# The last 32 recurrence steps in halves of 128 features, their five output operations on VectorE

## The chip, the cores and the metric

One core of one Trainium2 chip runs the kernel. The metric is device time in microseconds of the whole program, the median of several executions. All data are float32.

## The reference, cut to what matters

`x` has 8192 rows of 256 features. A graph-attention layer over an 8192 x 8192 mask is added to `x`; then an LSTM runs over the normalised rows and its output is added with a prefix and a suffix term:

```python
x = x + gnn(layernorm(x), adj)
x_proj = einsum('btd,gd->btg', layernorm(x), W_ih) + b_ih + b_hh
def step((h, c), xp):
    gates = xp + h @ W_hh.T
    i, f, g, o = split(gates, 4)
    c = sigmoid(f) * c + sigmoid(i) * tanh(g)
    h = sigmoid(o) * tanh(c)
logits = lstm_out @ W_lin.T + b_lin          # two per row
w = argmax(logits) * lstm_out                 # 0 or lstm_out
inc = cumsum(w);  prefix = inc - w;  suffix = inc[-1] - inc
x = x + 2.0 * lstm_out + prefix * fw_att + suffix * bw_att
```

Sigmoids are computed as tanh of half the argument, with the factors folded into the weights.

## The kernel before, in words

The 8192 rows stand as 128 partitions of 64 rows each: partition k holds rows 64k to 64k+63, and the LSTM runs for all 128 partitions at once, one row of each partition per step. A partition's start state is got by first running the recurrence over 32 rows ahead of it; the kernel then checks that the states met. The long part of the program does the attention tiles and, beside them, steps of the recurrence. The part that is changed comes after it: the block of 32 steps (`WARM = 32`, lines 1046 to 1201), in which nothing but the recurrence runs. Its steps are a first one, a loop of seven passes over four steps (`steps`, line 1033), and three more. After it come a check of the states (lines 1205 to 1226), and the last block (lines 1353 to 1383), which adds the totals over partitions and stores the output.

One step r of this block, each engine in its own written order, tied by semaphores:

- TensorE (`body`, line 1096): `h_part` (L1086) multiplies the transposed state with `whh`, in three column ranges (512, 256 and 256 wide), each with two contraction halves of 128, onto what `x_part` put there. Then `x_part(r+1)` (L1078) puts the next step's input projection into the other set of three PSUM banks by a product with the identity. Then it waits for the new `h`, transposes its two halves into one bank (L1103), and computes the two logits of the step before (`logits`, L1093). Then the next `h_part` waits for the copied transpose.
- ScalarE (line 1115): tanh of the three ranges (L1119), tanh of the cell (L1121), and the copy of the transposed state out of PSUM (L1123).
- VectorE (line 1139): `w1b` = (f part) x cell (L1142), `xn` = (i part) x (g part) (L1145), the cell `c2` (L1148), `h` (L1156), then `pick` for the step before (L1132, L1134, L1136): which logit is larger, and the running sum `S2`.
- GpSimd (line 1181), for the step before: x1 + h (L1189), S x fb0 (L1190), their sum (L1195), the new S x fb1 (L1197), and the difference, which is the output row (L1200). It starts when `pick` of its step is done, and the semaphore `last_out` tells VectorE's next `pick` and the loads that it has ended.
- SyncE (line 1052): loads the projections and `x1` of a step four steps ahead, and one row of stored bases.

Of the kernel before, what the change touches and what calls it, by code (L numbers as in the profile page):

```python
# [28 lines left out]
ALU = mybir.AluOpType  # L29
# [3 lines left out]
P = 128  # L33
# [15 lines left out]
def adj_ffn_kernel(nc, x, adj, w_gnn, a_pair, w_ih_t, w_hh_t, b_ih, b_hh, w_lin_t, b_lin, fw, bw, out):  # L49
# [19 lines left out]
    with ExitStack() as ctx:  # L69
# [6 lines left out]
        def sem(name):  # L76
            return ctx.enter_context(nc.semaphore(name))
# [945 lines left out]
        last_added = sem("last_added")  # L1023
# [3 lines left out]
        banks = [ps_g + ps_o[0:1], ps_t + ps_o[1:2]]  # L1027
# [18 lines left out]
        with nc.Block() as block:  # L1046
# [22 lines left out]
            def _(pe):  # L1069
                def x_part(r, s):  # L1070

                    u = s % 2
                    pe.wait_ge(xp_back[s], loads(r, s))
                    if not isinstance(r, int) or r >= 2:

                        pe.wait_ge(gates_tanh, 3 * r - 3)
                    for bank, (lo, hi) in zip(banks[u], parts):
                        last = nc.tensor.matmul(bank[:, 0:hi - lo], ident[:, :], xp_slot[s][:, lo:hi], start=True, stop=False)  # L1078
                    last.then_inc(x_part_mm, 1)

                def h_part(r, u, first):
                    if not first:
                        pe.wait_ge(last_hT, r)
                    for bank, (lo, hi) in zip(banks[u], parts):
                        for k in range(KD):
                            last = nc.tensor.matmul(bank[:, 0:hi - lo], hT_slot[1 - u][:, k, :], whh[:, k, lo:hi], start=False, stop=k == KD - 1)  # L1086
                        last.then_inc(gates_mm, 1)
# [8 lines left out]
                def body(r, s, first, final):  # L1096
# [4 lines left out]
                    pe.wait_ge(last_h, r + 1)  # L1101
                    for k in range(KD):
                        last = nc.tensor.transpose(ps_h[:, k * P:(k + 1) * P], h_slot[u][:, k * P:(k + 1) * P], ident[:, :])  # L1103
                    last.then_inc(last_hT_mm, 1)
# [5 lines left out]
                pe.wait_ge(last_hT, WARM)  # L1110
# [3 lines left out]
            def _(act):  # L1114
                def body(r, s, first, final):
# [4 lines left out]
                    act.wait_ge(last_cell, 3 * r + 3)  # L1120
                    nc.scalar.activation(w1[:, :], c2[:, :], ACT.Tanh, scale=0.5).then_inc(last_cell_tanh, 1)  # L1121
                    act.wait_ge(last_hT_mm, r + 1)
                    nc.scalar.copy(hT_slot[u][:, :, :].rearrange("p k q -> p (k q)"), ps_h[:, 0:D]).then_inc(last_hT, 1)  # L1123
# [3 lines left out]
            def _(dve):  # L1127
# [10 lines left out]

                def body(r, s, first, final):
# [7 lines left out]
                    dve.wait_ge(last_cell, 3 * r + 2)  # L1147
                    v.scalar_tensor_tensor(out=c2[:, :], in0=w1b[:, :], scalar=0.5, in1=xn[:, :],  # L1148
                                           op0=ALU.mult, op1=ALU.add).then_inc(last_cell, 1)
                    if not first:  # L1150

                        dve.wait_ge(last_added, r)
                        hold(dve)

                    dve.wait_ge(last_cell_tanh, r + 1)
                    v.scalar_tensor_tensor(out=h_slot[u], in0=xp[:, 3 * D:G4], scalar=1.0, in1=w1[:, :],  # L1156
                                           op0=ALU.add, op1=ALU.mult).then_inc(last_h, 1)
                    if not first:

                        dve.wait_ge(last_out, r)  # L1160
                        hold(dve)
                        pick(r - 1, 1 - u)
                steps(dve, body)
                dve.wait_ge(last_out, WARM)
                hold(dve)
                pick(WARM - 1, 1)

            @block.gpsimd
            def _(pool):

                pool.sem_inc(last_pick, 3)
                pool.sem_inc(last_out, 1)
                pool.sem_inc(last_added, 1)
# [6 lines left out]

                def body(r, s, first, final):
                    u = s % 2

                    base_of = wh[:, bass.ds(r + OFF, 1), 0:D].rearrange("k o d -> k (o d)")
                    pool.wait_ge(x1_back[s], loads(r, s))
                    hold(pool)
                    pool.wait_ge(last_pick, 3 * r + 6)
                    hold(pool)
                    nc.gpsimd.tensor_tensor(base_of, x1_slot[s], h_slot[u], ALU.add).then_inc(last_added, 1)  # L1189
                    nc.gpsimd.tensor_tensor(w3[:, :], S2[:, u, :], fb[:, 0, :], ALU.mult).then_inc(last_part, 1)  # L1190
                    pool.wait_ge(last_added, r + 2)
                    hold(pool)
                    pool.wait_ge(last_part, 3 * r + 1)
                    hold(pool)
                    nc.gpsimd.tensor_tensor(base_of, base_of, w3[:, :], ALU.add).then_inc(last_part, 1)  # L1195
                    pool.wait_ge(last_part, 3 * r + 2)
                    nc.gpsimd.tensor_tensor(w3[:, :], S2[:, 1 - u, :], fb[:, 1, :], ALU.mult).then_inc(last_part, 1)  # L1197
                    pool.wait_ge(last_part, 3 * r + 3)
                    hold(pool)
                    nc.gpsimd.tensor_tensor(base_of, base_of, w3[:, :], ALU.subtract).then_inc(last_out, 1)  # L1200
                steps(pool, body)


# [202 lines left out]
```

## Time and profile before

| | us |
|---|---|
| median of 3 executions | 2761.62 (2757.67 to 2763.15) |
| profiled execution, device time | 2755.08 |
| its span, first to last instruction | 2753.4 |
| from the block's first instruction of the 32 steps to the check | 2490.2 to 2715.5 |

| engine | busy us | share of the span |
|---|---|---|
| PE (TensorE) | 2589.6 | 94% |
| DVE (VectorE) | 2337.6 | 85% |
| ACT (ScalarE) | 2094.9 | 76% |
| POOL (GpSimd) | 428.5 | 16% |

PEld is TensorE's loading of weights, which overlaps its products. The shares are means over a long part with attention tiles and a short one of 225 us with the 32 steps; the change lies in the short one alone, so the timeline there is what counts. In a timeline row the columns are the start, the length, the engine, the line and operation, the tensors, how many instructions were merged, and in brackets how long the engine had been idle and what ended it. A matmul's end is modelled.

### The profile page before, as it was taken

The numbers are of one execution on the slowest core, as the hardware profiler recorded it, in microseconds if no ns is written. First come the engines' busy times: TensorE is split into PE (matmuls) and PEld (weight loads), VectorE is DVE, ScalarE is ACT, GpSimd is POOL, SyncE is SP. The second block draws the span as 40 slices with busy tenths as digits, with TensorE's granted clock in tenths as the row PEclk, the third lists the DMA queues.
The fourth block names the chain that finished last, engine by engine and source line by source line (L and its number), as shares of the span: only waits on it lengthen the run. The fifth ranks groups of instructions, "written<-read, shape, count | busy, mean of one in ns | idle before, by whom it ended". The sixth has DMA issues, their size and how long they took to land. (4 is left out here: it accounts for less than half of the span.)

```text
span 2753.4 us, 40400 instructions
## 1 busy us (share of the span) xinstructions
PE 2589.6 (94%) x10904; PEld 1989.2 (72%) x10904; DVE 2337.6 (85%) x3392; ACT 2094.9 (76%) x3107; POOL 428.5 (16%) x634
## 2 busy tenths in 40 slices
PE   4769999999999999999999999999999999987993
PEld 3557777777777777777877777777777777755661
DVE  4589999999999999999999999999999999943444
ACT  2578888888888888888888888888888888832330
POOL 3400000000000000000111111111111111213552
PEclk9989999999999999999999999999999999999996
DMA  9135555555555555555555555555665555512334
GB/s 260 45 84 145 145 142 137 135 138 138 138 137 139 138 140 145 141 141 145 145 150 138 133 136 135 135 148 141 149 149 139 134 135 134 135 63 78 122 114 138
DMA packets 106915, 370.58 MB, mean 135 GB/s; under 512 B 24448, under 2 KB 57728, under 8 KB 73984
## 3 DMA queue, kind: packets, MB, share of 16 engines
q1 hardware_dynamic: 91104, 320.09, 48.3%
q0 software_dynamic: 13824, 46.15, 4.4%
q10 hardware_dynamic: 1952, 3.94, 0.5%
q8 instruction: 14, 0.23, 0.0%
q14 instruction: 21, 0.17, 0.0%
HBM read 315.49 MB, written 54.59 MB: 134 GB/s over the span
## 5 line engine op out<-in xcount | busy, mean ns | idle before, releaser
L934 PE MATMUL ps_o<-wh,turnd 128*128 128x257 f32 x8192 | 1848.4, 381 | 16.0 <-DVE turnd L776 16.0
L934 PEld LDWEIGHTS ps_o<-wh,turnd 128*128 128x128 f32 x8192 | 1535.9, 190 | 288.8 <-issue 50.0
L637 ACT ACTIVATE ex<-raw,small 128x512 f32<-128x512 f32 x1024 | 677.3, 709 | 165.9 <-DVE small L762 165.9
L641 ACT ACTIVATE raw<-raw,small 128x512 f32<-128x512 f32 x1024 | 676.2, 708 | 0.0
L739 DVE CUSTOM_DVE_ANT_0 raw<-t_sb,raw 128x2048 f32<-128x2048 f32 x256 | 583.5, 2280 | 90.0 <-ACT raw L627 83.3
L769 DVE TENSOR_TENSOR raw<-ex,raw 128x1024 f32<-128x1024 f32 x512 | 612.4, 1211 | 33.1 <-ACT raw L641 30.0
L627 ACT ACTIVATE raw<-raw,small 128x2048 f32<-128x2048 f32 x256 | 504.3, 1994 | 169.9 <-DMA raw<-adj 156.9
L776 DVE STREAM_TRANSPOSE turnd<-raw 128x2048 f32<-128x2048 f32 x256 | 590.0, 2305 | 3.3 <-PE ps_o L934 0.7
L955 PE MATMUL ps_g<-wih,xnT 128*128 128x512 f32 x512 | 233.4, 599 | 0.7 <-ACT xnT L652 0.6
L964 PE MATMUL ps_g<-whh,hT 128*128 128x512 f32 x512 | 230.2, 592 | 1.2 <-ACT xp L659 1.2
L539 POOL TENSOR_TENSOR small<-small 128x1 f32<-128x1 f32 x64 | 44.2, 691 | 866.1 <-DVE small L818 866.1
L955 PEld LDWEIGHTS ps_g<-wih,xnT 128*128 128x128 f32 x512 | 97.9, 192 | 98.6 <-issue 93.5
L964 PEld LDWEIGHTS ps_g<-whh,hT 128*128 128x128 f32 x512 | 96.9, 189 | 97.8 <-issue 91.9
L547 POOL DMA_DIRECT2D xp_dram<-xp x64 | 34.4, 538 | 683.5 <-ACT xp L659 683.5
L1142 DVE SCALAR_TENSOR_TENSOR w1b<-xp,c 128x256 f32<-128x256 f32 x32 | 13.6, 426 | 69.0 <-ACT xp L1119 69.0
L564 POOL TENSOR_TENSOR base<-x,h 128x256 f32<-128x256 f32 x31 | 22.7, 732 | 314.4 <-DVE w1b L802 314.4
L663 ACT ACTIVATE gates<-ps_g 128x1024 f32<-128x1024 f32 x64 | 64.1, 1002 | 9.6 <-PE ps_g L964 9.6
L397 PE MATMUL ps_o<-turnd,raw 128*128 128x258 f32 x256 | 70.9, 401 | 0.0
L659 ACT COPY xp<-ps_g 128x1024 f32<-128x1024 f32 x64 | 63.6, 993 | 6.9 <-PE ps_g L955 6.9
L388 PE MATMUL ps_t<-ident,raw 128*128 128x128 f32 x128 | 25.6, 284 | 41.3 <-DVE raw L315 41.3
L315 DVE TENSOR_SCALAR raw<-wh,raw 128x256 f32 (+1 forms) x64 | 28.3, 444 | 36.7 <-PE ps_t L388 32.8
L1119 ACT ACTIVATE xp<-ps_g 128x512 f32<-128x512 f32 (+1 forms) x32 | 15.7, 491 | 51.4 <-PE ps_g L1086 51.4
(172 smaller groups left out, 1811.9 us busy)
## 6 DMA issues: line engine op xcount, KB each, us to landing
raw<-adj SPq DMA_DIRECT2D x1024, 256.0 KB, 8.7
xp_dram<-xp POOLq DMA_DIRECT2D x64, 512.0 KB, 2.9
raw<-xp_dram SPq DMA_DIRECT2D x32, 512.0 KB, 3.5
wh<-x SPq DMA_DIRECT2D x32, 256.0 KB, 10.5
x_in<-x SPq DMA_DIRECT2D x64, 128.0 KB, 6.9
x_dram<-x POOLq DMA_DIRECT2D x64, 128.0 KB, 2.5
out<-wh SPq DMA_DIRECT2D x8, 1024.0 KB, 7.8
base_dram<-base POOLq DMA_DIRECT2D x32, 128.0 KB, 4.4
```

Source lines behind the costliest of these rows:

```text
L397: last = nc.tensor.matmul(ps_o[u][:, 0:WX], hnT[:, u, k, :], w_sb[:, k, :], start=k == 0, stop=k == KD - 1)
L627: nc.scalar.activation(raw[:, u, g, :], raw[:, u, g, :], ACT.Relu, bias=BIG, scale=-1e38).then_inc(masked, 1)
L637: nc.scalar.activation(ex[:, h, g % 2, :], raw[:, u, g, c * W:(c + 1) * W], ACT.Exp, bias=BOUND1[u][:, g:g + 1], scale=1.0)
L641: last = nc.scalar.activation(piece, piece, ACT.Exp, bias=BOUND2[u][:, g:g + 1], scale=SLOPE)
L659: nc.scalar.copy(xp[:, :], ps_gg[:, :]).then_inc(in_ready, 1)
L663: nc.scalar.activation(gates[:, :], ps_gg[:, :], ACT.Tanh).then_inc(gate_act, 1)
L739: v.tensor_tensor_reduce(out=piece, in0=t_sb[:, :], in1=piece, scale=1.0, scalar=NONE_AT, op0=ALU.subtract, op1=ALU.max, accum_out=gm[:, u ...
L769: v.tensor_tensor(both, ex[:, h, :, :], both, ALU.max).then_inc(merged, 1)
L776: v.transpose(turnd[:, c % 2, :].rearrange("p (b g i) -> p g b i", g=SETS, i=R), quarter(u, c).rearrange("p g (b i) -> p g b i", i=R)).the ...
L934: last = nc.tensor.matmul(ps_o[u][:, 0:D + 1], turnd[:, c % 2, b * P:(b + 1) * P], wh[:, c * BQ + b, 0:D + 1], start=c == 0 and b == 0, st ...
L955: last = nc.tensor.matmul(ps_g[h], xnT[:, k, :], wih[:, k, h * HALF:(h + 1) * HALF], start=k == 0, stop=k == KD - 1)
L964: last = nc.tensor.matmul(ps_g[h], hT[:, k, :], whh[:, k, h * HALF:(h + 1) * HALF], start=False, stop=k == KD - 1, skip_group_check=True)
```

## The change

Cell, tanh of the cell, `h`, transposes and copy each become two instructions of 128 features. The two transposes go to two PSUM banks (`ps_h` and `ps_t[1]`), so the middle column range of both sets of banks shares `ps_t[0]`, and `x_part` waits for its tanh before it writes there. `h_part` waits for the first half of the state ahead of its first contraction half, and for the second ahead of its second. The five GpSimd operations of a step go to VectorE, into a function `output` that is called behind `h` and has `pick` in its middle; the semaphore `last_added` goes, and the wait of `pick` for `last_out` too.

```diff
-        banks = [ps_g + ps_o[0:1], ps_t + ps_o[1:2]]
+        banks = [[ps_g[0], ps_t[0], ps_o[0]], [ps_g[1], ps_t[0], ps_o[1]]]
+        turned_of = [ps_h, ps_t[1]]
...
-                    for bank, (lo, hi) in zip(banks[u], parts):
+                    for j, (bank, (lo, hi)) in enumerate(zip(banks[u], parts)):
+                        if j == 1 and not (isinstance(r, int) and r == 0):
+                            pe.wait_ge(gates_tanh, 3 * r - 1)
...
-                    if not first:
-                        pe.wait_ge(last_hT, r)
                     for bank, (lo, hi) in zip(banks[u], parts):
                         for k in range(KD):
+                            if not first and lo == 0:
+                                pe.wait_ge(last_hT, 2 * r - 1 + k)
...
-                    pe.wait_ge(last_h, r + 1)
-                    for k in range(KD):
-                        last = nc.tensor.transpose(ps_h[:, k * P:(k + 1) * P], h_slot[u][:, k * P:(k + 1) * P], ident[:, :])
-                    last.then_inc(last_hT_mm, 1)
+                    for k in range(KD):
+                        pe.wait_ge(last_h, 2 * r + (k + 1))
+                        nc.tensor.transpose(turned_of[k][:, 0:P], h_slot[u][:, k * P:(k + 1) * P], ident[:, :]).then_inc(last_hT_mm, 1)
...
-                    nc.scalar.activation(w1[:, :], c2[:, :], ACT.Tanh, scale=0.5).then_inc(last_cell_tanh, 1)
-                    act.wait_ge(last_hT_mm, r + 1)
-                    nc.scalar.copy(hT_slot[u][:, :, :].rearrange("p k q -> p (k q)"), ps_h[:, 0:D]).then_inc(last_hT, 1)
+                    for k in range(KD):
+                        act.wait_ge(last_cell, 4 * r + (k + 3))
+                        nc.scalar.activation(w1[:, k * P:(k + 1) * P], c2[:, k * P:(k + 1) * P], ACT.Tanh,
+                                             scale=0.5).then_inc(last_cell_tanh, 1)
+                    for k in range(KD):
+                        act.wait_ge(last_hT_mm, 2 * r + (k + 1))
+                        nc.scalar.copy(hT_slot[u][:, k, :], turned_of[k][:, 0:P]).then_inc(last_hT, 1)
...
+                def output(r, s):
+                    u = s % 2
+                    base_of = wh[:, bass.ds(r + OFF, 1), 0:D].rearrange("k o d -> k (o d)")
+                    dve.wait_ge(x1_back[s], loads(r, s))
+                    v.tensor_tensor(base_of, x1_slot[s], h_slot[u], ALU.add).then_inc(last_part, 1)
+                    v.tensor_tensor(w3[:, :], S2[:, u, :], fb[:, 0, :], ALU.mult).then_inc(last_part, 1)
+                    dve.wait_ge(last_part, 4 * r + 2)
+                    v.tensor_tensor(base_of, base_of, w3[:, :], ALU.add).then_inc(last_part, 1)
+                    pick(r, u)
+                    dve.wait_ge(last_pick, 3 * r + 6)
+                    v.tensor_tensor(w2[:, :], S2[:, 1 - u, :], fb[:, 1, :], ALU.mult).then_inc(last_part, 1)
+                    dve.wait_ge(last_part, 4 * r + 4)
+                    v.tensor_tensor(base_of, base_of, w2[:, :], ALU.subtract).then_inc(last_out, 1)
...
-                    v.scalar_tensor_tensor(out=c2[:, :], in0=w1b[:, :], scalar=0.5, in1=xn[:, :],
-                                           op0=ALU.mult, op1=ALU.add).then_inc(last_cell, 1)
+                    for k in range(KD):
+                        half = slice(k * P, (k + 1) * P)
+                        v.scalar_tensor_tensor(out=c2[:, half], in0=w1b[:, half], scalar=0.5, in1=xn[:, half],
+                                               op0=ALU.mult, op1=ALU.add).then_inc(last_cell, 1)
+                    for k in range(KD):
+                        half = slice(k * P, (k + 1) * P)
+                        dve.wait_ge(last_cell_tanh, 2 * r + (k + 1))
+                        v.scalar_tensor_tensor(out=h_slot[u][:, half], in0=xp[:, 3 * D + k * P:3 * D + (k + 1) * P], scalar=1.0,
+                                               in1=w1[:, half], op0=ALU.add, op1=ALU.mult).then_inc(last_h, 1)
                     if not first:
...
+                        output(r - 1, (s - 1) % BACK)
...
-                    nc.gpsimd.tensor_tensor(base_of, x1_slot[s], h_slot[u], ALU.add).then_inc(last_added, 1)
-                    nc.gpsimd.tensor_tensor(w3[:, :], S2[:, u, :], fb[:, 0, :], ALU.mult).then_inc(last_part, 1)
...
-                    nc.gpsimd.tensor_tensor(base_of, base_of, w3[:, :], ALU.add).then_inc(last_part, 1)
...
-                    nc.gpsimd.tensor_tensor(w3[:, :], S2[:, 1 - u, :], fb[:, 1, :], ALU.mult).then_inc(last_part, 1)
...
-                    nc.gpsimd.tensor_tensor(base_of, base_of, w3[:, :], ALU.subtract).then_inc(last_out, 1)
```

## Rows read from the trace of the kernel before

**Rows 1.** The page's first part: busy us of each engine, share, instructions.

```profile
PE 2589.6 (94%) x10904; PEld 1989.2 (72%) x10904; DVE 2337.6 (85%) x3392; ACT 2094.9 (76%) x3107; POOL 428.5 (16%) x634
```

**Rows 2.** Busy us (instructions) of PE, PEld, DVE, ACT, POOL by window; clock, DMA share, GB/s.

```profile
2508.61:2697.00 188.39, 176.65 (x683) 114.63 (x682) 93.38 (x200) 61.53 (x143) 104.69 (x143) 1.00 0.37 114
2700.97:2704.00 3.03, 1.06 (x5) 0.58 (x4) 2.29 (x4) 1.18 (x3) 2.43 (x3) 1.00 0.00 0
```

**Rows 3.** Timeline of step 1 of the 32: start us, length us, engine, line, operation.

```profile
2499.85 0.30 PEld L1086 LDWEIGHTS ps_t<-whh,xnT 128*128 128x128 f32 x2 [0.70 <-ACT xnT L1123]
...
2502.50 0.43 DVE L1142 SCALAR_TENSOR_TENSOR w1b<-xp,c 128x256 f32<-128x256 f32 x1 [3.67 <-ACT xp L1119]
...
2503.15 0.43 DVE L1145 SCALAR_TENSOR_TENSOR xn<-xp 128x256 f32<-128x256 f32 x1 [0.22 <-ACT xp L1119]
...
2503.40 1.45 PE L1078 MATMUL ps_g<-raw,ident 128*128 128x512 f32 x4
...
2503.61 0.42 DVE L1148 SCALAR_TENSOR_TENSOR c<-w1b,xn 128x256 f32<-128x256 f32 x1
...
2504.07 0.42 ACT L1121 ACTIVATE w<-c 128x256 f32<-128x256 f32 x1
...
2504.52 0.42 DVE L1156 SCALAR_TENSOR_TENSOR h<-xp,w 128x256 f32<-128x256 f32 x1 [0.48 <-ACT w L1121]
...
2505.12 0.38 PE L1103 MATMUL ps_h<-ident,h 128*128 128x128 f32 x2
2505.23 0.53 PEld L1093 LDWEIGHTS ps_x<-wl,xnT 128*128 128x128 f32 x4
...
2505.54 0.37 ACT L1123 COPY hT<-ps_h 128x256 f32<-128x256 f32 x1 [1.05 <-PE ps_h L1103]
2505.88 0.22 DVE L1132 TENSOR_SCALAR small<-ps_x,small 128x1 f32<-128x1 f32 x1 [0.94 <-PE ps_x L1093]
2505.96 0.30 PEld L1086 LDWEIGHTS ps_g<-whh,hT 128*128 128x128 f32 x2 [0.21 <-ACT hT L1123]
```

**Rows 4.** Timeline from step 31, the last, to the check of the states.

```profile
2700.97 0.43 DVE L1142 SCALAR_TENSOR_TENSOR w1b<-xp,c 128x256 f32<-128x256 f32 x1 [1.68 <-ACT xp L1119]
...
2702.29 0.83 DVE L1148 SCALAR_TENSOR_TENSOR c<-w1b,xn 128x256 f32<-128x256 f32 x1
...
2703.60 0.42 DVE L1156 SCALAR_TENSOR_TENSOR h<-xp,w 128x256 f32<-128x256 f32 x1 [0.48 <-ACT w L1121]
...
2704.90 0.22 DVE L1132 TENSOR_SCALAR small<-ps_x,small 128x1 f32<-128x1 f32 x1 [0.87 <-PE ps_x L1093]
...
2705.47 0.48 DVE L1136 SCALAR_TENSOR_TENSOR S<-turnd,small,S 128x256 f32<-128x256 f32 x1
...
2706.10 0.98 PE L1093 MATMUL ps_x<-wl,hT 128*128 128x2 f32 x4 [1.24 <-DVE S L1136]
...
2710.12 0.22 DVE L1132 TENSOR_SCALAR small<-ps_x,small 128x1 f32<-128x1 f32 x1 [4.17 <-POOL wh L1200]
...
2715.53 0.43 DVE L1209 TENSOR_TENSOR ends<-ends,h 128x256 f32<-128x256 f32 x1 [4.36 <-PEq L1046]
2715.88 0.42 DVE L1210 TENSOR_TENSOR ends<-ends,c 128x256 f32<-128x256 f32 x1
```

**Rows 5.** Groups by shape, mean ns of one before the second bar.

```profile
L761 DVE TENSOR_TENSOR small<-small 128x4 f32<-128x4 f32 x64 | 10.3, 162 | 2.2
L1374 DVE TENSOR_TENSOR w<-w,fb 128x256 f32<-128x256 f32 x1 | 0.4, 417 | 0.0
L1119 ACT ACTIVATE xp<-ps_g 128x512 f32<-128x512 f32 x16 | 9.6, 598 | 47.2 <-PE ps_g L1086 47.2
L1119 ACT ACTIVATE xp<-ps_o 128x256 f32<-128x256 f32 x32 | 12.3, 384 | 15.3 <-PE ps_o L1086 15.3
```

**Rows 6.** Instruction fetches of 2490 to 2716 us: queue, packets, MB, share of the DMA engines.

```profile
q8 instruction: 2, 0.03, 0.1%
```

**Rows 7.** The chain that ended last, in order of time: start us, us, what.

```profile
2726.89 2.20 DVEq L1353
```

More of the change, by code:

```diff
@@ L1022, in adj_ffn_kernel @@
         last_pick, last_part, last_out = sem("last_pick"), sem("last_part"), sem("last_out")
-        last_added = sem("last_added")
         bases_back, tables = sem("bases_back"), sem("tables")
         parts = [(0, 2 * D), (2 * D, 3 * D), (3 * D, G4)]
-        banks = [ps_g + ps_o[0:1], ps_t + ps_o[1:2]]
+        banks = [[ps_g[0], ps_t[0], ps_o[0]], [ps_g[1], ps_t[0], ps_o[1]]]
+        turned_of = [ps_h, ps_t[1]]
         h_slot = [flat[:, 1024:1024 + D], h2[:, :]]
@@ L1109, in _ @@
                 steps(pe, body)
-                pe.wait_ge(last_hT, WARM)
+                pe.wait_ge(last_hT, 2 * WARM)
                 logits(WARM - 1, 1)
@@ L1119, in body @@
                         nc.scalar.activation(xp[:, lo:hi], banks[u][j][:, 0:hi - lo], ACT.Tanh).then_inc(gates_tanh, 1)
-                    act.wait_ge(last_cell, 3 * r + 3)
-                    nc.scalar.activation(w1[:, :], c2[:, :], ACT.Tanh, scale=0.5).then_inc(last_cell_tanh, 1)
-                    act.wait_ge(last_hT_mm, r + 1)
-                    nc.scalar.copy(hT_slot[u][:, :, :].rearrange("p k q -> p (k q)"), ps_h[:, 0:D]).then_inc(last_hT, 1)
+                    for k in range(KD):
[5 more added lines that the diff above has]
+                        nc.scalar.copy(hT_slot[u][:, k, :], turned_of[k][:, 0:P]).then_inc(last_hT, 1)
                 steps(act, body)
@@ L1146, in body @@
                                            op0=ALU.add, op1=ALU.mult).then_inc(last_cell, 1)
-                    dve.wait_ge(last_cell, 3 * r + 2)
-                    v.scalar_tensor_tensor(out=c2[:, :], in0=w1b[:, :], scalar=0.5, in1=xn[:, :],
-                                           op0=ALU.mult, op1=ALU.add).then_inc(last_cell, 1)
-                    if not first:
[L1152 to L1162, printed above, removed]
+                    dve.wait_ge(last_cell, 4 * r + 2)
+                    for k in range(KD):
[7 more added lines that the diff above has]
+                                               in1=w1[:, half], op0=ALU.add, op1=ALU.mult).then_inc(last_h, 1)
+                    if not first:
+                        output(r - 1, (s - 1) % BACK)
+                dve.sem_inc(last_out, 1)
                 steps(dve, body)
-                dve.wait_ge(last_out, WARM)
-                hold(dve)
-                pick(WARM - 1, 1)
+                output(WARM - 1, BACK - 1)
             @block.gpsimd
@@ L1171, in _ @@
                 pool.sem_inc(last_pick, 3)
-                pool.sem_inc(last_out, 1)
-                pool.sem_inc(last_added, 1)
                 nc.gpsimd.memset(strict, 1.0).then_inc(tables, 1)
@@ L1179, in _ @@
                                         base=0, pattern=[[1, P]], channel_multiplier=-1).then_inc(tables, 1)
[L1181 to L1188, printed above, removed]
-                    nc.gpsimd.tensor_tensor(base_of, x1_slot[s], h_slot[u], ALU.add).then_inc(last_added, 1)
-                    nc.gpsimd.tensor_tensor(w3[:, :], S2[:, u, :], fb[:, 0, :], ALU.mult).then_inc(last_part, 1)
[L1191 to L1194, printed above, removed]
-                    nc.gpsimd.tensor_tensor(base_of, base_of, w3[:, :], ALU.add).then_inc(last_part, 1)
-                    pool.wait_ge(last_part, 3 * r + 2)
-                    nc.gpsimd.tensor_tensor(w3[:, :], S2[:, 1 - u, :], fb[:, 1, :], ALU.mult).then_inc(last_part, 1)
-                    pool.wait_ge(last_part, 3 * r + 3)
-                    hold(pool)
-                    nc.gpsimd.tensor_tensor(base_of, base_of, w3[:, :], ALU.subtract).then_inc(last_out, 1)
-                steps(pool, body)
         differ, differ_max = sem("differ"), sem("differ_max")
```

## The prediction, made before the changed kernel was run

> **What bounds the kernel now.** I read the page first: TensorE is busy 94% of the span and GpSimd 16% [rows 1]. That says little here, since the change lies in the last 225 us. So I went to the windows of that stretch and then to its timeline. In the windows the granted clock is 1.00 of full speed (the 2.4 GHz level), TensorE is busy 176.65 of 188.39 us, and GpSimd 104.69 us with 143 instructions, 0.73 us each [rows 2]. TensorE looks nearly full, but it stands still once a step. The timeline of step 1 shows the ring that sets the pace [rows 3]: first weight load of `h_part` (2499.85), `w1b` behind the first tanh (2502.50), `xn` behind the second (2503.15), cell (2503.61), tanh (2504.07), `h` (2504.52), transposes (2505.12), copy (2505.54), next `h_part` (2505.96). This turn took 6.11 us. But from `w1b` of step 1 (2502.50) to `w1b` of step 31 (2700.97) it is 198.47 us for 30 steps, 6.62 us each [rows 3, 4].
>
> Where the other 0.5 us comes from can be read too. In step 1 GpSimd had no output operation under way yet, and the cell took 0.42 us and `xn` 0.43 us. In step 31 the cell took 0.83 us, and GpSimd was busy 2.43 of the 3.03 us around it [rows 2 to 4]. Two things differ from step 1 in the steps between, GpSimd and the transfers, which keep the DMA engines 0.37 busy; but in step 31 the DMA share is 0.00 and the cell is still slow [rows 2]. So it is GpSimd that VectorE pays for. The Trainium skill ("Trainium Architecture — The Big Picture", the list of what to keep in mind) says that VectorE and GpSimd share a pair of SBUF ports under an exclusive lock, while DMA can't contend with an engine there; by that rule the whole 0.5 us goes with the GpSimd operations, which is what the comparison of steps gives.
>
> **The change, part by part.** I count from the first weight load of `h_part` as 0 and use step 1, which is the turn without GpSimd [rows 3].
>
> *Taking the operations off GpSimd* takes the step from 6.62 to 6.11 us. No load suffers: x1 of a step is fetched four steps ahead and its release (`last_out`) comes earlier than before.
>
> *The halves.* Up to `xn` nothing changes: `w1b` at 2.65, `xn` at 3.30, cell at 3.76. I need the price of 128 wide operations, which the trace lacks. VectorE: 162 ns for 4 columns and 417 for 256 [rows 5], so 1.01 ns a column, and 0.29 us for 128; the bounds are 0.21 (half of 0.42) and 0.42 (no cheaper at all). ScalarE: 598 ns for 512 and 384 for 256 [rows 5], 0.84 ns a column, so the tanh of 0.42 becomes 0.31 and the copy of 0.37 becomes 0.26, between 0.19 and 0.42 again. Two independent VectorE operations start 0.35 apart where one takes 0.43 (L1209 and L1210) [rows 4], so two halves start about 0.21 apart. Then: cell halves 3.76 to 4.05 and 3.97 to 4.26; tanh halves 4.09 to 4.40 and 4.30 to 4.61 (each 0.04 behind its cell half); `h` halves 4.43 to 4.72 and 4.64 to 4.93, against 5.09 for the whole `h` now (2504.94). If a half cost as much as a whole, the second `h` half would end at about 5.47.
>
> *TensorE takes over.* `x_part`'s first product starts at 3.55 (2503.40), and the transposes' first at 5.27 (2505.12), 1.72 later. That is `x_part` at full pace: half as many products as `h_part` (one contraction half in place of two), which takes 3.44 at that pace. So in step 1 the transposes came just as TensorE got free, and an `h` that is ready 0.2 us sooner doesn't move them: 5.27 stays. What is won is behind them. Now the copy starts 0.42 behind the first transpose, takes 0.37, and the next weight load follows 0.05 later, 0.84 in all. With halves the first copy has one transpose ahead of it, about 0.1 less, and takes 0.26: 0.31 + 0.26 + 0.05 = 0.62. But the logits' weight loads stand in TensorE's queue in between and end at 2505.23 + 0.53 = 2505.76, which is 0.64 behind the first transpose. So the next `h_part` can start at 5.27 + 0.64 = 5.91. The second copy (start-to-start some 0.2 later) ends well before the second contraction half needs it, 0.86 after the first. There are three more waits in this part of TensorE's queue; the trace shows no price for them, between 0 and 0.1 us (a released wait leaves 0.05 before the next load in the copy's case above, and two such in a row are the upper end). I take 0.04: 5.95 us a step. Bounds: 5.85 (the first load of a part hides behind the last product of the one before, 0.1 less) and 6.11 (the halves bring nothing).
>
> The new wait of `x_part` for the second tanh is covered: `x_part` reaches its second range 0.86 behind 3.55, at 4.41, and that tanh has ended at 3.27, since `xn` started at 3.30 behind it.
>
> *The five operations on VectorE.* They come behind the second `h` half (start 4.64), in queue order: x1 + h at 4.85, S x fb0 at 5.20, the sum of both at 5.64 (it waits for the one before: 0.42 + 0.02), then `pick`. Its first operation could start at 5.98; the logits come at 6.03 (2505.88 now, by the same place of the logits in TensorE's queue). From the first to the third of `pick` it is 0.57 us (2704.90 to 2705.47), and the third takes 0.48 [rows 4], so S x fb1 starts at 7.10 and the difference at 7.56, and VectorE can take the next operation at 7.91. Behind all this in VectorE's queue is the next step's `w1b`, for which the whole ring waits. It is due at 5.95 + 2.65 = 8.60. So 0.69 us of cover is left, and the five operations cost nothing on the ring. This is the point on which the forecast hangs: if they cost over 0.14 us more each than I take, every 0.1 us more of each adds 0.5 us to a step.
>
> *The sum.* Thirty steps: 198.47 - 30 x 5.95 = 19.97. Step 0, a turn of 6.11 too: 0.16. From the last `w1b` to the end of the last `h`: 3.05 now (2700.97 to 2704.02), 4.93 - 2.65 = 2.28 then: 0.77. The tail: now from 2704.02 to 2715.53 it takes 11.51 us, since VectorE's last `pick` waited 4.17 us for GpSimd and GpSimd then did the last row [rows 4]. Then VectorE does it in one run: output of step 30, 3.1 us from just before the end of `h`; the last step's logits start 0.15 behind S (2705.95 to 2706.10) and take 0.98, inside the difference and the first three operations of output 31; so output 31 takes 0.35 + 0.44 + 0.35 for those and 1.9 for the rest, and the two end at about 6.0; with the 0.34 us from the last GpSimd operation to the next block as now, 6.3. That saves 5.2. Together 26.1 us. The profiled execution's 2755.08 would become 2729.0 (span 2753.4 to 2727.3); it stands 6.5 us under the median of the runs shown, so the median goes from 2761.62 to 2735.5.
>
> A rule that speaks against halves: the Trainium skill ("VectorE: DVE Perf Modes", the section on the TRN2 errata) says that VectorE and ScalarE operations on SBUF pay a fixed cost per instruction, and advises tiles of 512 elements or more. The fixed part in these rows is about 160 ns; two more instructions a step on each of the two engines put some 0.3 us on each, but both have idle time and the ring passes one half of each pair.
>
> **The rivals.**
>
> *B, the ring or VectorE holds it above TensorE's pace.* The price of a half is nearer a whole, or waits on VectorE's own results cost more. Then the second `h` half comes at up to 5.47 and a step ends at 6.1 to 6.3; at 6.2 the 30 steps save 12.5, the rest 5.9: 18.3 us, 2743. For it: no 128 wide row exists, and VectorE has 0.69 us left only. Against it: the slopes are straight over three sizes. Chance 0.18.
>
> *C, a pass of VectorE's loop fetches its instructions anew.* VectorE gets seven operations more a step, with their waits, in a loop of four steps run seven times. A stall of VectorE's queue in the last block took 2.20 us [rows 7]; one for each of the seven passes would cost 15.4 us: 2751. Against it: two packets on that queue in the whole stretch now, over seven passes [rows 6]. The Trainium skill ("Runtime: NRT & Kernel Launch", instruction fetch mechanics) says that a taken branch out of the two pages held stalls for a fetch; nothing in the trace shows that this loop would leave them. Chance 0.05.
>
> *D, slower.* The five operations cost VectorE what they cost GpSimd, 0.73 us each [rows 2]: 3.65 us a step in place of my 1.93, 1.72 more against the cover of 0.69. `w1b` is then late by 1.03 and a step takes 6.98 us: 30 x 0.36 = 11 us more than now, 1 for step 0, and the tail wins nothing: about 2774. It decides from a total of 3.3 us for the five (1.93 + 0.69 of cover + the 0.67 won elsewhere), 0.66 each. Against it: the same operation on VectorE took 0.417 [rows 5]. Chance 0.04, with 0.02 besides for a wash.
>
> *E, better still.* Steps at 5.85 or the check's and totals' products at the higher clock after a shorter pause: 2731. Chance 0.06.
>
> **How the numbers follow.** A has 0.65, B 0.18, C 0.05, D 0.04, E 0.06, a wash 0.02. A alone, with steps of 5.88 to 6.03 and 3 us of scatter as in the three runs, is 2730 to 2741. The range takes in E and most of B: 2726 to 2748. A, B, C and E are faster by over 0.2% (5.5 us, about what a measurement of this kernel can tell from none), 0.94; the wash is 0.02 and D 0.04.
>
> **What would show it right or wrong.** Cell halves and `xn` without the 0.4 and 0.2 us on top; 0.29 us for a half on VectorE; weight loads of transposes with no idle time put down to `h`; the first `h_part` load right behind the logits' loads; idle time of some 0.6 us before `w1b`; steps of 5.95 from `w1b` to `w1b`; from the last `h` to the check 6.3 us. Wrong if VectorE goes without a pause from `output` into `w1b`, if TensorE still idles for `h`, or if a step differs by over 0.15 us.

## The result, and the profile of the changed kernel

The median fell from 2759.64 us (4 runs, 2757.20 to 2763.15) to 2730.15 us (4 runs, 2729.95 to 2733.56), by 29.5 us; the ratio is 0.9894, 95% interval 0.9882 to 0.9906. The forecast was 2735.5, 26.1 us less than the 2761.62 known then. Run once more, beside later experiments, the changed kernel took 2730.62 against 2760.26.

The two profiled executions differ by less, 2755.08 against 2733.56 us of device time. The reason stands ahead of the change: the first `w1b` of the 32 steps started at 2496.39 us before and at 2503.03 now, and that part differs from execution to execution of one kernel (in a second profiled execution of the same changed kernel it started at 2498.80, and over the nine profiled executions whose code is the same up to the 32 steps, from 2496.39 to 2503.12). So I compare from the first `w1b` to the check of the states: 219.14 us before (2496.39 to 2715.53), 191.41 now (2503.03 to 2694.44), 27.7 us less. The page's first part shows where work went; its columns are as in [rows 1].

```profile
PE 2583.7 (95%) x10904; PEld 1992.2 (73%) x10904; DVE 2386.6 (87%) x3616; ACT 2099.2 (77%) x3171; POOL 312.6 (11%) x474
```

GpSimd lost 116 us of work and VectorE gained only 49, though it took over all 160 operations and splits 64 more in two. One window row over the 30 steps from `w1b` to `w1b`, with the columns of [rows 2]:

```profile
2508.92:2685.83 176.91, 176.91 (x721) 123.08 (x721) 142.30 (x421) 68.05 (x210) 0.00 (x0) 1.00 0.39 122
```

Against [rows 2], TensorE is now busy for the whole of the stretch and the clock is the same. The length of a step is 176.91 / 30 = 5.90 us.

The timeline of one step of the changed kernel, lines left out; it answers to [rows 3]. The line numbers have moved: `h_part` is L1089, `x_part` L1081, transposes L1106, logits L1096, copy L1128, cell L1170, `h` L1175.

```profile
2594.72 0.30 PEld L1089 LDWEIGHTS ps_g<-whh,hT 128*128 128x128 f32 x2
...
2596.40 0.42 DVE L1157 TENSOR_TENSOR wh<-wh,w 128x256 f32 x1
...
2597.38 0.42 DVE L1162 SCALAR_TENSOR_TENSOR w1b<-xp,c 128x256 f32<-128x256 f32 x1 [0.55 <-ACT xp L1121]
...
2598.03 0.43 DVE L1165 SCALAR_TENSOR_TENSOR xn<-xp 128x256 f32<-128x256 f32 x1 [0.23 <-ACT xp L1121]
...
2598.27 1.02 PE L1081 MATMUL ps_g<-raw,ident 128*128 128x512 f32 x2
...
2598.49 0.50 DVE L1170 SCALAR_TENSOR_TENSOR c<-w1b,xn 128x128 f32<-128x128 f32 x2
...
2598.81 0.51 ACT L1124 ACTIVATE w<-c 128x128 f32<-128x128 f32 x2
...
2599.16 0.49 DVE L1175 SCALAR_TENSOR_TENSOR turnd<-xp,w 128x128 f32<-128x128 f32 x2 [0.17 <-ACT w L1124]
...
2599.78 0.14 PEld L1106 LDWEIGHTS ps_h<-ident,turnd 128*128 128x128 f32 x1
...
2599.99 0.27 PE L1106 MATMUL ps_h<-ident,turnd 128*128 128x128 f32 x1
...
2600.10 0.53 PEld L1096 LDWEIGHTS ps_x<-wl,hT 128*128 128x128 f32 x4
...
2600.30 0.27 ACT L1128 COPY xnT<-ps_h 128x128 f32<-128x128 f32 x1 [0.98 <-PE ps_h L1106]
...
2600.62 0.30 PEld L1089 LDWEIGHTS ps_g<-whh,xnT 128*128 128x128 f32 x2
...
2600.76 0.22 DVE L1137 TENSOR_SCALAR small<-ps_x,small 128x1 f32<-128x1 f32 x1
```

Read it from the bottom. The next `h_part` loads at 2600.62, just as the logits' loads end (2600.10 + 0.53) and 0.05 us after the copy's end (2600.30 + 0.27): the two are level, and no idle time is put down to either. The transposes' load at 2599.78 has no bracket either; the second `h` half had ended at 2599.65. `xn` and the two cell halves show none of the stretch of before. `w1b` comes after 0.55 us of idle time.

The end of the stretch, to be read against [rows 4]:

```profile
2685.83 0.43 DVE L1162 SCALAR_TENSOR_TENSOR w1b<-xp,c 128x256 f32<-128x256 f32 x1 [0.54 <-ACT xp L1121]
...
2687.61 0.49 DVE L1175 SCALAR_TENSOR_TENSOR h<-xp,w 128x128 f32<-128x128 f32 x2 [0.17 <-ACT w L1124]
...
2692.16 0.21 DVE L1137 TENSOR_SCALAR small<-ps_x,small 128x1 f32<-128x1 f32 x1
...
2693.70 0.42 DVE L1157 TENSOR_TENSOR wh<-wh,w 128x256 f32<-128x256 f32 x1
...
2694.44 0.43 DVE L1200 TENSOR_TENSOR ends<-ends,h 128x256 f32<-128x256 f32 x1 [0.32 <-PEq L1046]
```

Both last outputs now run in VectorE's queue without a wait for another engine, and from the end of `h` (2688.10) to the check it takes 6.34 us instead of 11.51.

### The profile page after: what moved, and what is told of

Same layout as the page of the kernel before. It is cut to its first block and busy times, and to the rows that moved or that the text cites. A ratio compares the mean times of both kernels' runs of the same rounds, so it can differ in the third digit from the quotient of the medians.

```text
span 2731.9 us, 40450 instructions
## 1 busy us (share of the span) xinstructions
PE 2583.7 (95%) x10904; PEld 1992.2 (73%) x10904; DVE 2386.6 (87%) x3616; ACT 2099.2 (77%) x3171; POOL 312.6 (11%) x474
## 5 line engine op out<-in xcount | busy, mean ns | idle before, releaser
L1121 ACT ACTIVATE xp<-ps_g 128x512 f32<-128x512 f32 x32 | 19.1, 598 | 76.6 <-PE ps_g L1089 76.6
L388 PEld LDWEIGHTS ps_t<-ident,raw 128*128 128x128 f32 x128 | 18.2, 148 | 50.7 <-DVE raw L315 23.1
```

## The experiments

The step in each is the mean of the 30 turns from the second `w1b` of the stretch to the last, in the profiled execution. Each ratio is against executions of the kernel before that ran beside the experiment: median 2759.02 us (15) for move only, halves only, three and six more operations; 2761.63 (7) for without logits, logits early, merged and merged late; 2760.26 (9) for the other three.

| kernel | median us (runs) | of the kernel before, 95% | us a step | last `w1b` to check |
|---|---|---|---|---|
| before, beside the changed one | 2760.26 (9) | | 6.62 | 14.56 |
| changed | 2730.62 (5) | 0.9900 (0.9887 to 0.9914) | 5.90 | 8.61 |
| move only | 2736.01 (4) | 0.9924 (0.9907 to 0.9940) | 6.11 | 8.78 |
| halves only | 2753.86 (10) | 0.9986 (0.9976 to 0.9995) | 6.47 | 14.63 |
| three more operations | 2732.31 (4) | 0.9910 (0.9894 to 0.9927) | 5.92 | 10.29 |
| six more operations | 2767.02 (6) | 1.0030 (1.0018 to 1.0043) | 6.94 | 12.29 |
| without logits | 2732.01 (4) | 0.9895 (0.9879 to 0.9912) | 5.90 | 8.61 |
| logits early | 2745.71 (4) | 0.9941 (0.9924 to 0.9957) | 6.34 | 8.61 |
| merged | 2736.61 (4) | 0.9911 (0.9894 to 0.9927) | 5.91 | 8.61 |
| merged, late | 2722.66 (4) | 0.9857 (0.9841 to 0.9873) | 5.51 | 8.62 |
| merged, apart | 2720.25 (4) | 0.9858 (0.9843 to 0.9873) | 5.51 | 8.62 |
| padded | 2732.82 (4) | 0.9905 (0.9890 to 0.9920) | 5.90 | 8.62 |

### One part of the change at a time

*Move only.* The kernel before, with the five operations on VectorE and everything 256 wide:

```diff
-                        dve.wait_ge(last_out, r)
-                        hold(dve)
-                        pick(r - 1, 1 - u)
+                        output(r - 1, (s - 1) % BACK)
...
-                steps(pool, body)
```

> Against the kernel before: only the five output operations move to VectorE; cell, tanh, h, transposes and copy stay 256 wide and the banks as they were. Theory (GpSimd's operations stretch xn and the cell by 0.5 us a step, the ring then closes in 6.11 us): 6.11 us from w1b to w1b in every step, xn 0.43 and cell 0.42 us, 30 x 0.51 = 15 us from the steps and 5.2 from the tail, median near 2739. Rival 1 (the stretch comes from the transfers or lasts): 6.6 us a step, only the tail is won, 2754. Rival 2 (the move alone already brings TensorE's pace): 5.9 us a step, 2730.

A step took 6.11 us, as expected, and the median was 2736.0, 3 us under the forecast of 2739. The timeline of a step of this kernel:

```profile
2602.53 0.42 DVE L1157 SCALAR_TENSOR_TENSOR w1b<-xp,c 128x256 f32<-128x256 f32 x1 [0.66 <-ACT xp L1119]
...
2603.18 0.42 DVE L1160 SCALAR_TENSOR_TENSOR xn<-xp 128x256 f32<-128x256 f32 x1 [0.23 <-ACT xp L1119]
...
2603.64 0.42 DVE L1163 SCALAR_TENSOR_TENSOR c<-w1b,xn 128x256 f32<-128x256 f32 x1
...
2605.99 0.30 PEld L1086 LDWEIGHTS ps_g<-whh,hT 128*128 128x128 f32 x2 [0.20 <-ACT hT L1123]
```

The cell takes 0.42 us here, in the middle of the stretch with all its transfers, where it took 0.83 beside GpSimd. So the stretch was GpSimd's and not the transfers'. The semaphores that went with the move are no rival: `h`, which waited for one of them, stood idle 0.48 us for the tanh in step 1 and in step 31 alike [rows 3, 4]. What is left over the changed kernel is in the last line: TensorE's loads wait 0.20 us for the 256 wide copy. That is the 0.21 us a step that the halves are worth on top.

*Halves only.* The changed kernel with its five operations back on GpSimd, behind the old semaphores:

```diff
+                    if not first:
+                        dve.wait_ge(last_added, r)
+                        hold(dve)
                     for k in range(KD):
                         half = slice(k * P, (k + 1) * P)
                         dve.wait_ge(last_cell_tanh, 2 * r + (k + 1))
...
-                        output(r - 1, (s - 1) % BACK)
+                        dve.wait_ge(last_out, r)
+                        hold(dve)
+                        pick(r - 1, 1 - u)
```

> Against the changed kernel: the halves stay, the five operations go back to GpSimd. Theory (the halves give h about 0.2 us and the copy 0.2 us of room ahead of TensorE, of which the 0.5 us stretch by GpSimd eats a part): h comes about 0.5 us later than in the changed kernel, where it was some 0.2 to 0.3 us ahead of TensorE, so a step takes 6.1 to 6.2 us and the tail its old 11.5: median near 2745. Rival (the two parts simply add: the halves are worth 0.21 us a step): 6.4 us a step, 2753. Rival 2 (TensorE's queue sets the pace alone): 5.9, 2738.

A step took 6.47 us and the median 2753.9: neither of the step lengths, but next to the rival that adds (6.4), and my 6.1 to 6.2 was wrong. Its timeline shows why:

```profile
2601.91 0.55 DVE L1148 SCALAR_TENSOR_TENSOR w1b<-xp,c 128x256 f32<-128x256 f32 x1 [1.40 <-ACT xp L1122]
...
2602.37 0.63 POOL L1202 TENSOR_TENSOR wh<-wh,w 128x256 f32 x1 [0.19 <-POOL w L1197]
...
2602.56 0.72 DVE L1151 SCALAR_TENSOR_TENSOR xn<-xp 128x256 f32<-128x256 f32 x1
...
2603.09 0.79 POOL L1204 TENSOR_TENSOR w<-S,fb 128x256 f32<-128x256 f32 x1
...
2603.32 0.90 DVE L1156 SCALAR_TENSOR_TENSOR c<-w1b,xn 128x128 f32<-128x128 f32 x2
...
2604.06 0.66 POOL L1207 TENSOR_TENSOR wh<-wh,w 128x256 f32 x1 [0.19 <-POOL w L1204]
...
2604.40 0.67 DVE L1164 SCALAR_TENSOR_TENSOR turnd<-xp,w 128x128 f32<-128x128 f32 x2 [0.17 <-ACT w L1125]
...
2604.92 0.14 PEld L1107 LDWEIGHTS ps_h<-ident,turnd 128*128 128x128 f32 x1 [0.63 <-DVE turnd L1164]
```

I had taken the stretch as the fixed 0.5 us of before. It isn't fixed. In the mean of steps 2 to 31, `w1b`, `xn`, the cell and `h` took 0.43, 0.60, 0.83 and 0.43 us before; here `w1b` and `xn` take 0.53 and 0.75, the two cell halves 0.90 together and the two `h` halves 0.72 (0.49 each pair in the changed kernel). So four operations of the ring are stretched where two were. In the step shown it is 2.51 us from the start of `xn` to the end of the `h` halves (2602.56 to 2605.07) where the changed kernel takes 1.62 (2598.03 to 2599.65), and TensorE waits 0.63 us for it. The halves alone are worth 0.15 us a step, the move alone 0.51, both 0.72.

How long a stretched operation takes follows a rule that the rows show. The same stretch of the kernel before, to be read with the cell of [rows 4] (2702.29, 0.83 us):

```profile
2701.05 0.93 POOL L1195 TENSOR_TENSOR wh<-wh,w 128x256 f32<-128x256 f32 x1 [0.18 <-POOL w L1190]
...
2701.62 0.64 DVE L1145 SCALAR_TENSOR_TENSOR xn<-xp 128x256 f32<-128x256 f32 x1 [0.22 <-ACT xp L1119]
2702.05 0.79 POOL L1197 TENSOR_TENSOR w<-S,fb 128x256 f32<-128x256 f32 x1
```

GpSimd's operations end at 2701.98 and 2702.84, and the two of VectorE that started meanwhile at 2702.26 and 2703.12: each 0.28 us later. All 60 such `xn` and cells of steps 2 to 31 end 0.278 to 0.287 us after the GpSimd operation that was under way when they started; with halves the 30 `xn` end 0.277 to 0.283 after it, and the 60 first halves of cell and `h`, 128 wide, 0.145 to 0.151. An operation of 0.42 us that starts in the last 0.14 us of GpSimd's thus loses next to nothing: the `h` of those 30 steps took 0.424 to 0.437 us, with GpSimd's last operation still under way at their start. The Trainium skill ("SBUF — State Buffer", the rule on the shared port pair) says that whichever of a VectorE operation with two SBUF inputs and a GpSimd operation that reads SBUF starts first holds the pair for its whole length and the other blocks. The trace agrees: VectorE's operation ends a fixed time after the other's end, however long the two overlap, and is not slowed in proportion to the overlap. It goes the other way too: GpSimd's L1195 took 0.93 us, started while `w1b` ran, where it took 0.64 with VectorE idle (2712.93).

### How much VectorE can take

To measure the cover of `w1b`, three or six operations of 128 x 256 were added behind each output, into tensors that nobody reads (three targets are shown; `csum` and `base` and the last quarter of `gates` come to them for six):

```diff
+                    for e in [gates[:, 0:D], gates[:, D:2 * D], gates[:, 2 * D:3 * D]]:
+                        v.tensor_tensor(e, S2[:, 1 - u, :], fb[:, 1, :], ALU.mult)
```

> The changed kernel with three more operations of 128 x 256 on VectorE behind each output (about 0.35 us each from start to start, 1.05 in all, into tensors that nobody reads). VectorE idles 0.55 us before w1b in the changed kernel. The prediction as it stands says that what goes past the cover of w1b lengthens the ring by as much: +0.5 us a step, 6.4, median near 2745. Theory now: w1b may be 0.31 us late before xn is late (xn waits for the second tanh), and h was about 0.3 us ahead of TensorE, so the cover is about 1.15 us: no change, 5.9 us a step, 2731 or 2732 (the last two outputs take 2 us more in the tail).

> The changed kernel with six more operations on VectorE behind each output, about 2.1 us. Theory (cover 1.15 us, then every 0.1 us counts): +0.95 us a step, 6.85, VectorE without a pause from the last added operation into w1b, 30 us from the steps and 4 from the tail, 2764. By the cover as the prediction put it (0.55 us measured): +1.55 us a step, 7.45, 2782.

With three more the mean step is 5.92 us and with six 6.94. One turn in each mean is longer than the rest, since `w1b` moves late once (6.27 and 7.27 us), and with six one more is 7.19; the other turns from there on are about 5.91 and 6.92. The timeline of the kernel with three more:

```profile
2512.62 0.49 DVE L1177 SCALAR_TENSOR_TENSOR turnd<-xp,w 128x128 f32<-128x128 f32 x2 [0.17 <-ACT w L1124]
...
2513.20 0.14 PEld L1106 LDWEIGHTS ps_h<-ident,turnd 128*128 128x128 f32 x1
...
2598.79 1.09 DVE L1159 TENSOR_TENSOR gates<-S,fb 128x256 f32<-128x256 f32 x3
...
2599.79 0.42 DVE L1164 SCALAR_TENSOR_TENSOR w1b<-xp,c 128x256 f32<-128x256 f32 x1
...
2600.13 0.42 DVE L1167 SCALAR_TENSOR_TENSOR xn<-xp 128x256 f32<-128x256 f32 x1
...
2601.25 0.49 DVE L1177 SCALAR_TENSOR_TENSOR h<-xp,w 128x128 f32<-128x128 f32 x2 [0.17 <-ACT w L1124]
...
2601.64 0.14 PEld L1106 LDWEIGHTS ps_h<-ident,h 128*128 128x128 f32 x1
...
2672.15 0.49 DVE L1177 SCALAR_TENSOR_TENSOR h<-xp,w 128x128 f32<-128x128 f32 x2 [0.17 <-ACT w L1124]
...
2672.50 0.14 PEld L1106 LDWEIGHTS ps_h<-ident,h 128*128 128x128 f32 x1
```

VectorE has no pause ahead of `w1b` or `xn`, yet TensorE doesn't wait: `xn` starts 0.34 us after `w1b`, as soon as VectorE can take it, where it starts 0.65 after it in the changed kernel since it waits there for the second tanh. So a late `w1b` first eats that pause.

The lead of `h` over TensorE is no further room of the same kind. From the start of the first `h` half to the transposes' load it is 0.62 or 0.63 us in the changed kernel in every step but the last; with three more it is 0.58, then 0.39, then 0.35 us in the three places shown, about 0.01 less each step. VectorE's turn of 5.91 us is that much longer than TensorE's 5.90, since `output` stands behind `h` in VectorE's queue and a late `h` makes the next `w1b` late as well. The lead is used up once, and not anew in each turn. With six more it is gone from the third step on, and it shows as a wait (`PEld` idle for `h`):

```profile
2600.13 0.49 DVE L1177 SCALAR_TENSOR_TENSOR turnd<-xp,w 128x128 f32<-128x128 f32 x2 [0.18 <-ACT w L1124]
2600.47 0.14 PEld L1106 LDWEIGHTS ps_h<-ident,turnd 128*128 128x128 f32 x1 [1.16 <-DVE turnd L1177]
```

An added operation takes 0.335 us from start to start, so three are 1.00 us and six 2.01. Taken from turns of 5.91 and 6.92 us, both leave 4.91: that is VectorE's own turn without pauses, and what it can take before it sets the pace is 5.90 - 4.91 = 0.99 us a step, not the 0.69 of the prediction. The pauses of the changed kernel add up to the same: from the last output operation to `w1b` 0.98 us where 0.34 would do (2596.40 to 2597.38), from `w1b` to `xn` 0.65 where 0.34 would do, and 0.04 ahead of `pick`. With 2.01 us beyond the changed kernel the program is slower than before (ratio 1.0030), so rival D's mechanism is real. By this sum the 0.72 us that a step had gained would be used up at some 1.7 us more, which is an estimate: no run stands between 1.00 and 2.01.

### What TensorE's queue hides

*Without logits.* The two products of the logits are left out, their semaphore is given by an increment:

```diff
-                    for k in range(KD):
-                        last = nc.tensor.matmul(ps_x[:, 0:2], hT_slot[u][:, k, :], wl[:, k, :], start=k == 0, stop=k == KD - 1)
-                    last.then_inc(last_logit, 1)
+                    pe.sem_inc(last_logit, 1)
```

> The changed kernel without the products of the logits (left out: the running sum then uses whatever stands in the bank); their semaphore is given by a plain increment. Theory (the logits' loads stand where the first copy would be waited for, 0.53 us against a copy that comes 0.62 to 0.64 behind the first transpose): the copy takes their place, a step stays at 5.9 us and TensorE now idles 0.5 us a step for the copy; median near 2730. Rival (TensorE's sum of work alone sets the step): 5.9 - 0.53 = 5.4 us, 2714.

The step stayed at 5.90 us. The wait is 0.48 us, nearly the 0.53 of the loads that went (columns as before, `PEld` line of this kernel):

```profile
2602.83 0.27 PE L1104 MATMUL ps_h<-ident,h 128*128 128x128 f32 x1
...
2603.14 0.27 ACT L1126 COPY hT<-ps_h 128x128 f32<-128x128 f32 x1 [0.98 <-PE ps_h L1104]
...
2603.45 0.30 PEld L1089 LDWEIGHTS ps_g<-whh,hT 128*128 128x128 f32 x2 [0.48 <-ACT hT L1126]
```

A TensorE that is busy 100% of a stretch was thus no proof that its sum of work sets the length: half a microsecond of it a step stands in a wait that is there anyway.

*Logits early.* The same products, moved from behind the transposes to behind `h_part`:

```diff
                         last.then_inc(gates_mm, 1)
+                    if not first:
+                        logits(r - 1, 1 - u)
...
-                    if not first:
-                        logits(r - 1, 1 - u)
```

> The changed kernel with the logits of the step before ahead of x_part (behind h_part, whose transposed state they use) instead of behind the transposes. Same work. Theory (they are free only where they fill the wait for the copy): transposes 0.53 us later, then a wait for the copy that nothing fills: 6.4 us a step, 2746. Rival (sum of work alone): 5.9, 2730.

6.34 us a step and 2745.7, with the same 0.48 us of idle time ahead of `h_part`'s load as without logits. So the place of the logits is worth 0.44 us a step, 0.1 less than the length of their loads when they stand alone.

### A version that beats both

If the wait for the copy can be filled, the logits can leave it to something that has to be done anyway. In the merged kernel the two logit columns are appended to the third range of `h_part` (258 columns), with a zero pair beside the projection, so that their four loads go; in the late one the third range of `x_part` goes behind the transposes (shown; merged alone keeps all three ahead of them):

```diff
-                            last = nc.tensor.matmul(bank[:, 0:hi - lo], hT_slot[1 - u][:, k, :], whh[:, k, lo:hi], start=False, stop=k == KD - 1)
+                            last = nc.tensor.matmul(bank[:, 0:hi - lo + more], hT_slot[1 - u][:, k, :], whh[:, k, lo:hi + more], start=False, stop=k == KD - 1)
...
                     if not final:
-                        x_part(r + 1, (s + 1) % BACK)
+                        for j in range(2):
+                            x_range(r + 1, (s + 1) % BACK, j)
                     for k in range(KD):
                         pe.wait_ge(last_h, 2 * r + (k + 1))
                         nc.tensor.transpose(turned_of[k][:, 0:P], h_slot[u][:, k * P:(k + 1) * P], ident[:, :]).then_inc(last_hT_mm, 1)
-                    if not first:
-                        logits(r - 1, 1 - u)
...
+                    if not final:
+                        for j in range(2, 3):
+                            x_range(r + 1, (s + 1) % BACK, j)
```

> The changed kernel with the two logit columns appended to the last range of h_part (258 columns in place of 256, weights and a zero pair of columns beside the projection), so that the logits' own four weight loads and products go; nothing is left out. Theory: as without logits, the copy's wait takes their place, 5.9 us a step, the tail some 1 us shorter: 2729. Rival (sum of TensorE's work): 5.4, 2714.

> As the merged one, and the last range of x_part (0.43 us) goes behind the transposes, into the wait for the copy. Theory: the transposes start when h is ready or TensorE free, at 4.9 us, the copy 0.62 later, TensorE's own sum is 5.4: 5.55 us a step, 31 x 0.35 = 11 us less than the changed kernel, 2718. Rival (the added waits or the order of banks cost as much as they give): 5.9, 2730.

Merged alone left the step at 5.91, as without logits. With `x_part`'s last range in the gap it is 5.51 us, 0.39 less:

```profile
2600.51 0.49 DVE L1184 SCALAR_TENSOR_TENSOR h<-xp,w 128x128 f32<-128x128 f32 x2 [0.17 <-ACT w L1128]
2600.86 0.14 PEld L1105 LDWEIGHTS ps_h<-ident,h 128*128 128x128 f32 x1 [0.17 <-DVE h L1184]
...
2601.14 0.30 PEld L1084 LDWEIGHTS ps_o<-raw,ident 128*128 128x128 f32 x2
...
2601.56 0.32 PEld L1094 LDWEIGHTS ps_g<-whh,hT 128*128 128x128 f32 x2
...
2604.23 0.43 DVE L1171 SCALAR_TENSOR_TENSOR w1b<-xp,c 128x256 f32<-128x256 f32 x1 [0.18 <-ACT xp L1125]
```

Now `h` is late for TensorE by 0.17 us, and VectorE idles only 0.18 us ahead of `w1b`: neither has a long pause left. The turns here are 5.48 to 5.50 us, but each of the six from one pass of the loop to the next is 5.56 to 5.61, with a wait of TensorE's loads for the copy; the changed kernel shows no such difference.

But both medians lay 5 to 8 us over their forecasts. For merged, 1 us of it is that the tail was not shorter, as I had expected (8.61 us, as in the changed kernel). The steps held, so the rest stood ahead of them: the first `w1b` came at 2504.11 and 2505.02 us, 1 to 2 us later than in any kernel whose code there is the same (up to 2503.12). Their weight tensor had rows of 1026 for 1024 elements, which moves every tensor behind it in SBUF. Two kernels tested that: the changed kernel with the longer rows only, and the late merged one with the widened range copied, at the start of the block, to a buffer that is free by then.

```diff
-        whh = sb("whh", [P, KD, G4])
+        whh = sb("whh", [P, KD, G4 + 2])
...
-                act.dma_start(whh[:, :, :], w_hh_t.rearrange("(k p) g -> p k g", p=P)).then_inc(row_loaded, 16)
+                act.dma_start(whh[:, :, 0:G4], w_hh_t.rearrange("(k p) g -> p k g", p=P)).then_inc(row_loaded, 16)
```

```diff
+        last_w = raw[:, 1, 0, 0:KD * (D + 2)].rearrange('p (k g) -> p k g', k=KD)
...
+                v.tensor_copy(last_w[:, :, D:D + 2], wl[:, :, :]).then_inc(zeroed, 1)
+                v.tensor_copy(last_w[:, :, 0:D], whh[:, :, 3 * D:G4]).then_inc(zeroed, 1)
```

> The changed kernel once more, beside the next three on the same chip: 5.90 us a step, 0.9894 of the kernel before within its interval, near 2731.

> The changed kernel with two unused columns behind each row of the recurrent weights (1026 for 1024), as the merged kernels had; every tensor behind them in SBUF moves by 16 bytes. Theory (the merged kernels lost some 5 us ahead of the 32 steps by this shift alone): as the changed kernel in the 32 steps, 5 us more ahead of them, 2736. Rival (it was something else in them, or scatter): 2731.

> As the late merged kernel, but the widened last range of weights is a copy in a buffer that is free in this block, made at its start, so that nothing moves ahead of it. Theory: 5.50 us a step as there and the part ahead as in the changed kernel, 2717 to 2718. Rival (the loss ahead of the steps is no matter of the shift): 2722 as there.

The padded kernel lay at 2732.8, between the two forecasts, with the first `w1b` at 2500.14; the one with the copy apart at 2720.3, over the 2717 to 2718, with it at 2501.65. The intervals of the padded and the changed kernel overlap widely. The shift alone isn't shown to cost 5 us; whether it has a part in it, or the executions scatter ahead of the change, stays open. The copy apart is the fastest kernel of the study: 0.9858 of the time of before, against 0.9900 for the changed one on the same chip.

## Why the prediction was right, and where a step of it was not

- *GpSimd's operations stretch VectorE's by 0.5 us a step.* Held: with them on VectorE and nothing halved a step is 6.11 us, the length forecast from step 1 [rows 3].
- *The length of a half.* 0.29 us on VectorE, 0.31 for the tanh, 0.26 for the copy were forecast from slopes; the cell halves took 0.288 us in the mean of 64, the tanh halves 0.304, the copies 0.267 and 0.271. The second `h` half ended 4.93 us after the first load of `h_part` (2599.65 less 2594.72), as worked out.
- *The step is 5.27 + 0.64 on TensorE, and 0.04 for three more waits.* The term for the waits was too large: it measured nothing that can be read. The loads of two `h_part`s are 5.90 us apart, where 5.91 was worked out and 5.95 taken. This term is the whole of what the sum lacked: 31 x 0.05 = 1.6 us, 27.7 measured from `w1b` to the check against 26.1. The medians' 29.5 has 1.8 us more. No run assigns them; they are less than the scatter ahead of the change (2496.39 to 2503.12).
- *The copy takes over right behind the logits.* Held to 0.01 us, and the run without logits showed it from the other side.
- *The five operations cost nothing on the ring.* Held. The last of them started 7.58 us after the first load, where 7.56 was forecast, and the transposes waited for `h` in the last step alone, which has no `x_part`.
- *The cover behind them is 0.69 us, and 0.1 us more in each of the five costs 0.5 us beyond it.* The size of the cover failed, though the median didn't depend on it. The pause ahead of `w1b` is 0.64 us from start to start, near the 0.69; but the prediction took the time at which `w1b` is due for the time at which the ring is lost, and left out the pause of 0.31 us before `xn` and 0.04 before `pick`. Measured, the cover is 0.99 us. What it said of the cost beyond held: from 1.00 to 2.01 us more, a turn grew by 1.01. So rival D's threshold of 0.66 us an operation was too low, by 0.3 us over the five: it is 0.72, just under the 0.73 that D feared (an estimate from these turns), and rival B's worry that VectorE had little left was too large.
- *The tail saves 5.2 us.* 11.51 became 6.34: 5.17. From the last `w1b` to the end of `h`, 2.27 us against a forecast of 2.28.
- *C, fetching code anew.* All 31 turns, the seven passes of the loop and the steps around it, are 5.89 or 5.90 us each. It did not happen.

Of the experiments' expectations, these were wrong. For the halves alone I took the stretch of before as given, and a step was 6.47 us where 6.1 to 6.2 was expected. For the added operations I counted the lead of `h` as cover and had 1.15 us where 0.99 was measured, so six more cost more (6.94 for 6.85, 2767.0 us for 2764). The medians of merged, merged late and merged apart lay 7.6, 4.7 and 2.3 to 3.3 us over theirs, in the part ahead of the steps and, for merged, in a tail that didn't shrink.

## What to carry to other kernels

Where a timeline has one step without the suspected neighbour (here step 1, before GpSimd's first output), that step is the forecast for taking the neighbour away; look for it before reasoning about ports. An engine at 100% may still hold work that costs nothing: ask of each piece whether it stands in a wait that something else would leave, and where such a wait is, put into it work that must be done anyway. And the room of a queue isn't the idle time before the next operation: add up all the pauses of one whole turn of it. A lead over another engine doesn't count, since it can be spent only once.

## What the runs showed of the hardware

- A VectorE operation of two SBUF inputs that started while a two-input GpSimd operation was under way ended a fixed time after GpSimd's: 0.28 us when 256 wide (0.42 alone), 0.15 when 128 wide (0.29 alone). So it took up to twice its time and more: the cell 0.83 us for 0.42 [rows 4], the first cell half 0.70 for 0.29. The total depends on which operations meet, so it changes when the schedule around them does: the same five GpSimd operations cost 0.51 us a step in the kernel before (6.62 against 6.11) and 0.57 in the one with halves (6.47 against 5.90).
- Three more waits a step in TensorE's queue left no cost that can be read: 5.90 us a step, where 5.91 was worked out without them.
- Four weight loads for products of 2 columns took 0.53 us behind the transposes and lengthened the stream by 0.44 us between long products (6.34 against 5.90).
